# Attention and mixture of experts in one kernel: q, k and v of all batches projected in the run-up and parked in DRAM, unused expert rows cleared by scatters, the experts' middle layer in two banks

## The chip, the cores and the metric

The kernel runs on one core of a Trainium2 chip. The metric is the device time of one execution in microseconds (us). A core has five engines with queues of their own, which meet only at semaphores: TensorE (PE, matmuls into PSUM), VectorE (DVE), ScalarE (ACT, activations), GpSimd (POOL) and SyncE (SP, which here only issues DMAs). PSUM has eight banks of 128 partitions by 512 fp32: `psS` has four, `psM` two, `psV` and `psX` one each.

## What is computed

16 batches of 512 tokens of width 128, 16 heads of 8; 8 experts with hidden size 256, two for each token:

```python
xn = layernorm(x)
q, k, v = split(xn @ Wqkv.T + bqkv)             # 16 heads of width 8
attn = softmax(q @ k.T / sqrt(8)) @ v           # per head
gate = softmax(xn @ gate_w + gate_b); topk_vals, topk_idx = top_k(gate, 2)
h = gelu(xn @ w1 + b1); h = gelu(h @ w2 + b2); expert_out = h @ w3 + b3
ffn = sum(topk_vals * expert_out[topk_idx])     # two experts per token
out = x + attn @ Wo.T + bo + ffn
```

## The kernel before

Everything but the experts' weights is fp32. q and k are split into three bf16 parts each (`split`, L443, on POOL), written to DRAM in nine stacked copies (`write_rows`, L304, six DMAs of 384 KB) and read back as `qstack` and `kstack` (`read_rows`, L326, per four heads), so that one bf16 matmul of 72 rows gives a score as exact as fp32.

**The loop over batches.** A batch is 16 units (`UNITS`), each one block of 128 keys for four heads. In each unit PE makes scores into `psS` (L717 by `quarters`), ACT takes the exponential of two banks at a time (L696), and one unit later PE multiplies with v (L743). Beside this, PE makes the scores of the *next* batch a first time into `psM` and `psX` (`max_tiles`, 64 tiles in a batch) and DVE takes the maximum of each row of them (L982). The negative maximum is split in three (`split_max`, L984), turned and sent through DRAM (`write_max`, `read_max`) into three more rows of `qstack`: the next batch's first score waits for them (`s_mrow`).

**The boundary between two batches** is a list of steps that PE, ACT and DVE walk through in the same order (`between`, L197): the turning of the maxima, the last probs-times-v unit, `xq_turn` (turns the rows of batch b+3), four `out` transposes with a normalisation each on DVE, `q_proj`, `k_proj` (of batch b+3), `v_proj` (of batch b+1), `att_turn`, `wo`. For the projections SP copies the normalised rows (`xq_rows`), keeps the turned rows of a batch in DRAM (`keep_rows`) and loads them again for v (`xvT`). POOL splits q and k of batch b+3 when the boundary is over, and SP writes their rows then.

**Experts.** Tokens are sorted by expert into 72 tiles of 256 slots in DRAM (`xs_d`). POOL scatters every token's row twice (`scatter`, L520, one indirect DMA for 128 rows), paced by `scatter_unit` over the first four batches. Slots that no token takes must not hold stray values, so SP clears all of `xs_d` in the run-up (`clear`, L297, 18 DMAs of 512 KB). In the boundaries of batches 4, 5 and 6 (`MOE0`, `MOE1`) 24 tiles each are worked on: turn the slots' rows (L803, `psS` bank 2), first layer (`up`, bank 0), second layer (`mid`, bank 1), third layer (`down`, bank 3), with a Gelu on ACT behind the first two (L650) in two halves. From batch 7 on POOL gathers each token's two results (`gather`, L527), weighs and adds them (`combine`, L538); SP stores the output.

**Run-up.** x is loaded in four groups of four batches, normalised by DVE (`statistics`, `normalise`, L974), turned on PE; batches 0 to 2 are projected, split and written. The gate's logits of four batches at a time are made by `gate` (L854) on PE, the last of them between the row maxima of batch 0. The routing (`route`, on DVE and POOL) runs beside these maxima, `place_experts` (L1079, on DVE) after them.

Of the kernel before, what the change touches and what calls it, by code (L numbers as in the profile page):

```python
# [35 lines left out]
ETILES = 72  # L36
WCOLS = HID + 2 * HID + 2 * D + D + 4
W2AT, W3AT, B3AT, BIAT = HID, 3 * HID, 3 * HID + 2 * D, 3 * HID + 3 * D
MOE0, MOE1, PER = 4, 7, 24
# [7 lines left out]
def build_block_kernel(nc, x, wq, wk, wv, wo, bq, bk, bv, bo, gate_w, gate_b, wall, ident, tri, iota, prio, out):  # L47

    with ExitStack() as ctx:
# [16 lines left out]
        slots = sb("slots", [P, 2, TILES], U32)  # L66
        etile = sb("etile", [P, ETILES], U32)
        xq_rows = sb("xq_rows", [P, CH, D])
        xqT, xvT = sb("xqT", [P, SEQ]), sb("xvT", [P, SEQ])
# [22 lines left out]
        def blocks(n, count):  # L92
# [4 lines left out]
        first_parts = [parts] + [blocks(4 + SPLITS * g, SPLITS).bitcast(BF16)  # L97
                                 .rearrange("p (s i t) -> p s i t", s=2, i=SPLITS) for g in range(2)]
        first_xT = [xqT, xvT, xqT]
        gate_xT = [blocks(10 + i, 1) for i in range(4)]  # L100
# [4 lines left out]
        zeros = flat(h1)  # L105
# [9 lines left out]
        counts, end, base = xT[0][:, 0:5 * NE], xT[1][:, 0:NE], xT[1][:, NE:2 * NE]  # L115
# [15 lines left out]
        xt_d = nc.dram_tensor("turned_rows", [NB, P, SEQ], F32, kind="Internal").ap()  # L131
# [9 lines left out]
        s_const, s_zero, s_cst, s_zset = sem("s_const"), sem("s_zero"), sem("s_cst"), sem("s_zset")  # L141
# [3 lines left out]
        CLEAR = 8 * P  # L145
# [13 lines left out]
        s_xqrow, s_xqt, s_xq = sem("s_xqrow"), sem("s_xqt"), sem("s_xq")  # L159
        s_keep, s_xvT = sem("s_keep"), sem("s_xvT")  # L160
        s_qp, s_kp, s_qf, s_kf = sem("s_qp"), sem("s_kp"), sem("s_qf"), sem("s_kf")
        s_part, s_rows = sem("s_part"), sem("s_rows")
# [9 lines left out]
        s_scat = [sem(f"s_scat{i}") for i in range(4)]  # L172
# [12 lines left out]
        GATES_FIRST = 11  # L185
# [8 lines left out]
        AUX_MOE = ["max_turn", "v_proj", "pv_last", "xq_turn", "q_proj", "k_proj",  # L194
                   "out0", "out1", "out2", "out3", "att_turn", "wo"]

        def between(b, moe):  # L197
            if not moe:
                return [(a, None) for a in AUX if (has_qk(b) or a not in ("xq_turn", "q_proj", "k_proj"))
                        and (has_next(b) or a not in ("max_turn", "v_proj"))]  # L200
            aux = [(a, None) for a in AUX_MOE]
            steps = aux[0:3] + [("slot_turn", 0), aux[3], ("slot_turn", 1), ("up", 0)] + aux[4:6]
            aux = aux[6:]
# [24 lines left out]
        def turned_out(c, moe):  # L228

            return (psV[:, :], psM[:, 1, :], psM[:, 0, :], psX[:, :])[c] if moe else psS[:, c, :]  # L230

        def settle(eng):

            eng.sem_inc(s_settled, 1)

# [7 lines left out]
        SEGMENTS = (0, 4, 8, 12, NB)  # L243
# [16 lines left out]
        def combine_unit(g):  # L260
            return max(UNITS * MOE1 + PACE * g + 7, UNITS * (g + 1) + 1)

        def steps_of(b, u):
            now = UNITS * b + u
            return [(g, 2 * (now - combine_unit(g))) for g in range(NB - 1)
                    if isinstance(b, int) and 0 <= now - combine_unit(g) < CH]
# [15 lines left out]
        def _(sp):  # L282
# [14 lines left out]
            def clear(first, last):  # L297

                for r in range(first * CLEAR, last * CLEAR, CLEAR):
                    sp.dma_start(xs_d[r:r + CLEAR, :].rearrange("(p r) d -> p (r d)", p=P)  # L300
                                 .rearrange("p (i k) -> p i k", i=2),
                                 zeros[:, None, :].to_broadcast([P, 2, SEQ])).then_inc(s_zero, 16)

            def write_rows(g, pair, par, parts=parts):  # L304
# [7 lines left out]
                for i in range(SPLITS):  # L312
                    for side in range(2):
# [4 lines left out]
                            .then_inc(s_rows, 16)  # L318

            def keep_rows(g, src):  # L320

                sp.wait_ge(s_xq, g + 1)
                settle(sp)
                sp.dma_start(xt_d[bass.ds(g, 1)].rearrange("b p t -> (b p) t"), src[:, :]).then_inc(s_keep, 16)

            def read_rows(par, q):  # L326
                for side, stack in ((0, qstack), (1, kstack)):
# [26 lines left out]
            sp.wait_ge(s_zset, 1)  # L354
            clear(0, 6)
            for g in range(3):
                if g:
# [831 lines left out]
```

## Time and profile before

| | |
|---|---|
| time, median of 3 runs | 1214.69 us (1212.25 to 1216.21) |
| the profiled execution | 1216.45 us, its span 1214.6 us |
| busy: PE, DVE, ACT, POOL | 1108.6 us (91%), 836.5 (69%), 696.9 (57%), 511.4 (42%) |
| chain that ended last, by engine | PE 82%, DVE 12%, ACT 2%, POOL 1%, DMA 1%, SP's queue 1% |
| moved by DMA | 191.20 MB, mean 157 GB/s |

The profile is one execution, read by the hardware profiler; times in it count from the start of the span. A group of instructions on one line of the code has a busy time, a mean for one, and the idle time of its engine just ahead of it with the releaser that ended it. Matmul ends are modelled, so the distance between the starts of two matmuls says more than their length. The granted clock of PE (PEclk) is 1.00 at 2.4 GHz and 0.50 at 1.2 GHz.

### The profile page before, as it was taken

The numbers are of one execution on the slowest core, as the hardware profiler recorded it, in microseconds if no ns is written. First come the engines' busy times: TensorE is split into PE (matmuls) and PEld (weight loads), VectorE is DVE, ScalarE is ACT, GpSimd is POOL, SyncE is SP. The second block draws the span as 40 slices with busy tenths as digits, with TensorE's granted clock in tenths as the row PEclk, the third lists the DMA queues.
The fourth block names the chain that finished last, engine by engine and source line by source line (L and its number), as shares of the span: only waits on it lengthen the run. The fifth ranks groups of instructions, "written<-read, shape, count | busy, mean of one in ns | idle before, by whom it ended". The sixth has DMA issues, their size and how long they took to land.

```text
span 1214.6 us, 30422 instructions
## 1 busy us (share of the span) xinstructions
PE 1108.6 (91%) x12577; PEld 600.1 (49%) x12578; DVE 836.5 (69%) x1618; ACT 696.9 (57%) x932; POOL 511.4 (42%) x606
## 2 busy tenths in 40 slices
PE   3286898999999999999999999999999999999985
PEld 2131343434446887378854888343444444344332
DVE  5988878898895224922277222979889897898920
ACT  2120566676676445754467444767667676676764
POOL 5702877877722000020000100656667666674421
PEclk9665799999999999999999999999999999999998
DMA  7891245364574775557763774636545364363100
GB/s 261 275 293 56 58 121 166 112 207 139 163 234 115 222 223 182 168 158 224 223 212 94 203 224 154 177 101 181 168 105 183 89 200 150 103 191 93 37 22 10
DMA packets 137242, 191.20 MB, mean 157 GB/s; under 512 B 13536, under 2 KB 107488, under 8 KB 137056
## 3 DMA queue, kind: packets, MB, share of 16 engines
q1 hardware_dynamic: 128912, 172.46, 47.7%
q0 software_dynamic: 8192, 16.79, 4.7%
q8 instruction: 100, 1.64, 0.6%
q14 instruction: 38, 0.31, 0.1%
HBM read 111.87 MB, written 73.92 MB: 153 GB/s over the span
## 4 chain that ended last, share of the span: by engine, by line
PE 82%; DVE 12%; ACT 2%; issue 1%; POOL 1%; DMA 1%; SPq 1%; POOLq 0%; DVEq 0%
PE psV L743 17%; PE psS L717 17%; PE psM L717 12%; PE psS L821 10%; PE psS L831 6%; PE psX L717 6%; PE psS L811 5%; DVE mx L982 5%; DVE xn L974 2%; PE psS L803 1%; PE psV L792 1%; ACT probs L696 1%; PE psM L772 1%; PE psS L784 1%; PE psM L765 1%
## 5 line engine op out<-in xcount | busy, mean ns | idle before, releaser
L696 ACT ACTIVATE probs<-psS 128x1024 f32<-128x1024 f32 x512 | 494.5, 1021 | 182.9 <-PE psS L717 181.5
L982 DVE TENSOR_REDUCE mx<-psM 128x1 f32<-128x512 f32 x688 | 447.7, 683 | 18.8 <-PE psM L717 7.6
L717 PE MATMUL psS<-qstack,kstack 75*32 75x512 bf16 x4096 | 310.1, 381 | 7.7 <-DMA qstack<-max_rows 5.2
L717 PE MATMUL psM<-kstack,qstack 72*32 72x512 bf16 x2752 | 262.4, 394 | 12.6 <-DVE mx L982 12.5
L743 PE MATMUL psV<-probs,v_s 128*32 128x512 f32 x2048 | 269.5, 602 | 0.6 <-ACT probs L696 0.6
L982 DVE TENSOR_REDUCE mx<-psX 128x1 f32<-128x512 f32 x336 | 229.1, 682 | 6.0 <-PE psX L717 1.7
L650 ACT ACTIVATE h<-psS,w_e 128x256 f32<-128x256 f32 x288 | 120.7, 470 | 151.1 <-PE psS L821 149.4
L533 POOL DMA_INDIRECT w_e<-slot_outs,slots x128 | 121.8, 952 | 141.9 <-ACT probs L696 107.5
L717 PEld LDWEIGHTS psM<-kstack,qstack 72*32 72x32 bf16 x2752 | 73.3, 96 | 193.9 <-DVE mx L982 133.2
L717 PEld LDWEIGHTS psS<-qstack,kstack 75*32 75x32 bf16 x4096 | 106.3, 97 | 114.9 <-ACT probs L696 20.4
L1029 DVE COPY xT<-psS 128x256 f32<-128x256 f32 x72 | 30.6, 424 | 169.6 <-PE psS L803 169.6
L523 POOL DMA_INDIRECT slot_rows<-xn,slots x128 | 123.0, 961 | 38.7 <-issue 31.9
L717 PE MATMUL psX<-kstack,qstack 72*32 72x512 bf16 x1344 | 135.6, 393 | 3.2 <-DVE mx L982 3.2
L821 PE MATMUL psS<-h,w_e 128*128 128x256 f32 x576 | 136.2, 379 | 0.0
L821 PEld LDWEIGHTS psS<-h,w_e 128*128 128x128 f32 x576 | 104.1, 190 | 12.6 <-ACT h L650 1.4
L560 POOL TENSOR_TENSOR xres<-xres,bo_s 128x512 f32<-128x512 f32 x16 | 20.7, 1296 | 204.5 <-DMA xres<-in_x 204.3
L549 POOL TENSOR_SCALAR w_e<-w_e,gate 128x128 f32<-128x128 f32 x128 | 45.2, 370 | 102.9 <-ACT probs L696 40.8
L743 PEld LDWEIGHTS psV<-probs,v_s 128*32 128x32 f32 x2048 | 61.1, 111 | 48.7 <-ACT probs L696 1.8
L831 PE MATMUL psS<-w_e,h 128*128 128x128 f32 x576 | 81.7, 285 | 0.1
L717 PEld LDWEIGHTS psX<-kstack,qstack 72*32 72x32 bf16 x1344 | 35.9, 96 | 85.0 <-DVE mx L982 51.3
L452 POOL TENSOR_SCALAR parts<-qk_f 128x512 bf16<-128x512 f32 x28 | 17.3, 619 | 139.9 <-issue 125.1
L811 PE MATMUL psS<-xT,w_e 128*128 128x256 f32 x288 | 74.0, 379 | 0.0
(149 smaller groups left out, 863.9 us busy)
## 6 DMA issues: line engine op xcount, KB each, us to landing
w_e<-in_wall SPq DMA_DIRECT2D x72, 578.0 KB, 4.1
stack_rows<-parts SPq DMA_DIRECT2D x84, 384.0 KB
qstack<-stack_rows SPq DMA_DIRECT2D x64, 288.0 KB
kstack<-stack_rows SPq DMA_DIRECT2D x64, 288.0 KB
slot_rows<-h SPq DMA_DIRECT2D x18, 512.0 KB, 9.5
xs<-slot_rows SPq DMA_DIRECT2D x72, 128.0 KB, 3.9
slot_outs<-ys SPq DMA_DIRECT2D x72, 128.0 KB, 4.0
stack_rows<-probs SPq DMA_DIRECT2D x12, 384.0 KB
```

The lines of the kernel that those rows point to most:

```text
L523: pool.indirect_dma_start(out=xs_d, out_offset=bass.IndirectOffsetOnAxis(ap=slots[:, k, t:t + 1], axis=0), in_=xn[:, t, :], in_offset=None ...
L533: pool.indirect_dma_start(out=gathered[g % 2][:, CH * k + c, :], out_offset=None, in_=ys_d, in_offset=bass.IndirectOffsetOnAxis(ap=slots[: ...
L549: pool.tensor_scalar(rows[:, c, :], rows[:, c, :], (gate1, gate2)[k][:, t:t + 1], 0.0, ALU.mult, ALU.add).then_inc(s_weigh, 1)
L650: act.activation(dst[:, c, :], psS[:, bank, c * SLOT:(c + 1) * SLOT], ACT.Gelu, bias=w_e[t % WBUFS][:, at + c:at + c + 1]).then_inc(done, 1)
L696: act.activation(probs[:, u % CH, 2 * half:2 * half + 2, :], psS[:, 2 * half:2 * half + 2, :], ACT.Exp, scale=SCALE).then_inc(s_exp, 1)
L717: mm = pe.matmul(dst[32 * n:32 * (n + 1), :], lhsT[:, 32 * n:32 * (n + 1)], rhs, start=True, stop=True, tile_position=(0, 32 * n))
L743: mm = pe.matmul(psV[32 * j:32 * (j + 1), :], v_s[par][:, kc, at:at + 32], probs[:, u % CH, j, :], start=(kc == 0 and not second), stop=(k ...
L811: mm = pe.matmul(psS[:, 0, c * SLOT:(c + 1) * SLOT], w[:, c * P:(c + 1) * P], xT[t % 2][:, :], start=True, stop=True)
L821: mm = pe.matmul(psS[:, 1, c * SLOT:(c + 1) * SLOT], w[:, at:at + P], h1[:, k, :], start=(k == 0), stop=(k == 1))
L831: mm = pe.matmul(psS[:, 3, c * P:(c + 1) * P], h2[:, k, c * P:(c + 1) * P], w[:, at:at + D], start=(k == 0), stop=(k == 1))
L982: dve.reduce_max(mx[:, c, col:col + 1], max_banks[(CH * h + c) % 3], AX.X).then_inc(s_mx, 1)
L1029: dve.tensor_copy(xT[t % 2][:, :], psS[:, 2, 0:SLOT]).then_inc(s_xT, 1)
```

## The change

q, k and v of all 16 batches are projected in the run-up. `AHEAD_OF_MAX`, `BESIDE_MAX` and `BEHIND_MAX` write out the order in which PE and ACT turn, gate and project: all turns and gates and six projections ahead of the row maxima of batch 0, twenty steps between them, three batches behind them. Batches 0 to 2 go to `split` directly as before; of the others q with k and v are parked in DRAM (`park_qk`, `park_v`) and loaded again by SP in batch b for batch b+3 and b+1. v's bias is added by POOL (`place_v`) in place of DVE. `xq_turn` and the three projections leave the boundary; the `out` transposes go into `psV`, `psM` and `psX` in all batches.

The 18 clearing DMAs go. DVE works out which slots stay unused, and POOL clears these by 16 more scatters (`scatter_spare`) after the tokens' scatters. The scatters are spread over four and a half batches, the experts move to batches 5 to 7, and the output of a batch waits for its own scatters (seven segments in place of four). Gathers come every 7 units in place of 8, and a combine that would begin in the last four units of a batch begins with the next.

`split` and the six DMAs of `write_rows` move from after the boundary into the batch (POOL at unit 6, SP after unit 11). The rows of ones in `kstack` come by DMA in place of two memsets on POOL. In the experts `mid` becomes `mid0` and `mid1` in banks 1 and 3 with the slot turn between them, `down` moves to bank 2, which the slot turn uses too, and the waits on the Gelus are per half.

```diff
-MOE0, MOE1, PER = 4, 7, 24
+MOE0, MOE1, PER = 5, 8, 24
+        AHEAD_OF_MAX = [("turn", 0), ("q", 0), ("k", 0), ("turn", 1), ("v", 0), ("deviation", 1), ("q", 1), ("k", 1),
+                        ("turn", 2), ("v", 1), ("q", 2), ("k", 2), ("turn", 3), ("v", 2), ("gates", 0),
+                        ("deviation", 2)] + project(3) + [("logits", 0)] + \
+            quads_of("turn", 4, 8) + [("gates", 1), ("deviation", 3)] + project(4) + [("logits", 1)] + \
+            quads_of("turn", 8, 12) + [("gates", 2)] + project(5) + [("logits", 2)] + \
+            quads_of("turn", 12, 16) + [("gates", 3), ("q", 6), ("logits", 3)]
+        BESIDE_MAX = [("k", 6), ("v", 6)] + sum([project(g) for g in range(7, 13)], [])
+        BEHIND_MAX = sum([project(g) for g in range(13, NB)], [])
+        ROUTED = (3, 5, 6, 7, 8, 10)
-        AUX = ["max_turn", "pv_last", "xq_turn", "out0", "out1", "out2", "out3", "q_proj", "v_proj",
-               "att_turn", "k_proj", "wo"]
+        AUX = ["max_turn", "pv_last", "out0", "out1", "out2", "out3", "att_turn", "wo"]
...
-                steps.append(("mid", t))
+                steps.append(("mid0", t))
+                if t + 2 < PER:
+                    steps.append(("slot_turn", t + 2))
+                steps.append(("mid1", t))
                 if t + 1 < PER:
                     steps.append(("up", t + 1))
-                if t + 2 < PER:
-                    steps.append(("slot_turn", t + 2))
...
-        SEGMENTS = (0, 4, 8, 12, NB)
+        SEGMENTS = (0, 1, 2, 3, 4, 8, 12, NB)
-        PACE = 8
+        PACE = 7
         def scatter_unit(t):
-            return 3 + t * 12 // 16 if t < UNITS else UNITS - 1 + (t - UNITS) * 47 // 48
+            return 2 + 70 * t // TILES
+        def spare_unit(k):
+            return 72 + k // 2
         def gather_unit(g):
-            return UNITS * MOE1 + PACE * g
+            return UNITS * MOE1 + PACE * g + 2
         def combine_unit(g):
-            return max(UNITS * MOE1 + PACE * g + 7, UNITS * (g + 1) + 1)
+            at = max(gather_unit(g) + 7, UNITS * (g + 1) + 1)
+            return at if at % UNITS < 12 else at - at % UNITS + UNITS
...
+            def park_qk(g):
+                sp.wait_ge(s_qf, g + 1)
+                sp.wait_ge(s_kf, g + 1)
+                sp.dma_start(qk_d[g], qk_out[g % 3].rearrange("p s t -> p (s t)")).then_inc(s_park_qk[g % 3], 16)
...
                 if has_qk(b):
-                    sp.wait_ge(s_xqt, b + 3)
-                    sp.dma_start(xq_rows[:, :, :], xn[:, bass.ds(CH * (b + 3), CH), :]).then_inc(s_xqrow, 16)
+                    sp.wait_ge(s_part, 8 * (b + 3))
+                    sp.wait_ge(s_park_qk[(b + 3) % 3], 16 * ((b + 3) // 3))
+                    sp.dma_start(qk_f[:, :, :].rearrange("p s t -> p (s t)"), qk_d[b + 3]).then_inc(s_qk_in, 16)
...
                         sp.wait_ge(s_st, 2 * UNITS * b + 2 * CH * (q + 1))
                         read_rows(par, q)
+                        if q == 2 and has_qk(b):
+                            write_rows(b + 3, i + (par + 3) // 2, 1 - par)
...
+                    if u == 2 and has_next(b):
+                        place_v(b + 1)
+                    if u == 6 and has_qk(b):
+                        split(b + 3)
...
                     if kind == "slot_turn":
                         pe.wait_ge(s_xs[t % XBUFS], landed)
-                        if t:
+                        if t == 1:
                             pe.wait_ge(s_xT, n)
+                        elif t:
+                            pe.wait_ge(s_xT, n)
+                            pe.wait_ge(s_y, AHEAD + n - 2)
...
-                    elif kind == "mid":
-                        pe.wait_ge(s_h1, 2 * n + 2)
+                    elif kind in ("mid0", "mid1"):
+                        c = int(kind[3])
                         if t:
-                            pe.wait_ge(s_h2, 2 * n)
+                            pe.wait_ge(s_h2, 2 * n - 1 + c)
+                        for k in range(2):
+                            if c == 0:
+                                pe.wait_ge(s_h1, 2 * n + k + 1)
+                            at = W2AT + k * HID + c * P
+                            mm = pe.matmul(psS[:, MID_BANKS[c], 0:SLOT], w[:, at:at + P], h1[:, k, :],
+                                           start=(k == 0), stop=(k == 1))
...
-            for h in range(HEADS):
-                gate(GATES_FIRST + h)
-                max_tiles(0, 0, 0, CH * h, CH * (h + 1))
+            for kind, g in AHEAD_OF_MAX:
+                run_up(kind, g)
+            for n in range(4 * HEADS):
+                max_tiles(0, 0, 0, n, n + 1)
+                while done < (n + 1) * len(BESIDE_MAX) // (4 * HEADS):
+                    run_up(*next(beside))
...
             step("max_turn", None, -1, 1)
+            for kind, g in BEHIND_MAX:
+                run_up(kind, g)
+            pe.wait_ge(s_qf, NB)
+            pe.wait_ge(s_kf, NB)
...
             def scattered(b):
-                if is_moe[0]:
-                    scattered_all(dve)
-                else:
-                    dve.wait_ge(s_scat[0], 2 * 16 * CH * (SEGMENTS[1] - SEGMENTS[0]))
+                first = SEGMENTS[segment(b)]
+                dve.wait_ge(s_scat[segment(b)], 2 * 16 * CH * (SEGMENTS[segment(b) + 1] - first))
```

## Rows read from the trace of the kernel before

**Rows 1.** The chain that ended last, whole span: start, us, what
```profile
170.51 1.90 DVE mx L982 x3
...
225.12 1.90 DVE mx L982 x3
...
373.90 1.90 DVE mx L982 x3
...
796.99 1.90 DVE mx L982 x3
...
1105.04 1.90 DVE mx L982 x3
```

**Rows 2.** Timeline of the run-up and batch 0: start, us, engine, line, out<-in [idle before]
```profile
12.47 4.19 DVE L974 TENSOR_SCALAR xn<-xn,small 128x128 f32<-128x128 f32 x16
...
20.63 0.69 ACT L668 ACTIVATE qk_f<-psM,bq_s 128x512 f32<-128x512 f32 x1 [2.10 <-PE psM L844]
...
67.00 1.29 DVE L982 TENSOR_REDUCE mx<-psM 128x1 f32<-128x512 f32 x2 [1.78 <-PE psM L717]
...
114.81 0.68 DVE L982 TENSOR_REDUCE mx<-psM 128x1 f32<-128x512 f32 x1
...
123.51 1.04 PE L717 MATMUL psS<-qstack,kstack 75*32 75x512 bf16 x8 [5.23 <-DMA qstack<-max_rows]
...
184.46 0.69 DVE L1024 TENSOR_TENSOR xn<-psV,xres 128x512 f32<-128x512 f32 x1 [5.27 <-DMA slot_rows<-xn,slots]
```

**Rows 3.** Timeline of PE at three boundaries: ends of batches 2, 13 and 14
```profile
278.06 1.06 PE L743 MATMUL psV<-probs,v_s 128*32 128x512 f32 x8
...
284.90 0.61 PE L717 MATMUL psS<-qstack,kstack 75*32 75x512 bf16 x8
...
1108.37 1.07 PE L743 MATMUL psV<-probs,v_s 128*32 128x512 f32 x8
...
1115.16 0.62 PE L717 MATMUL psS<-qstack,kstack 75*32 75x512 bf16 x8
...
1157.88 1.06 PE L743 MATMUL psV<-probs,v_s 128*32 128x512 f32 x8
...
1165.51 1.05 PE L717 MATMUL psS<-qstack,kstack 75*32 75x512 bf16 x16
```

**Rows 4.** Timeline of DVE, splitting the maxima at the ends of batches 2 and 12
```profile
276.66 0.20 DVE L988 TENSOR_SCALAR mparts<-mx 128x64 bf16<-128x64 f32 x1
...
1056.05 1.21 DVE L988 TENSOR_SCALAR mparts<-mx 128x64 bf16<-128x64 f32 x1
```

**Rows 5.** Timeline of the experts after batch 4: lead-in, then starts of three tiles
```profile
377.22 1.16 PE L772 MATMUL psM<-wv_s,xvT 128*128 128x128 f32 x8
...
380.83 1.28 ACT L650 ACT_TABLE_LOAD   x1
...
452.09 1.89 PE L821 MATMUL psS<-h,w_e 128*128 128x256 f32 x8
...
455.90 1.89 PE L821 MATMUL psS<-h,w_e 128*128 128x256 f32 x8
...
459.83 1.89 PE L821 MATMUL psS<-h,w_e 128*128 128x256 f32 x8
```

**Rows 6.** Windows: stretch, length, busy us per engine (count), PEclk, DMA share, GB/s
```profile
80.00:90.00 10.00, 8.84 (x64) 2.24 (x56) 8.37 (x18) 2.51 (x3) 1.21 (x2) 0.50 1.05 387
...
296.00:300.00 4.00, 4.00 (x64) 1.60 (x60) 4.00 (x8) 3.27 (x4) 3.07 (x4) 1.00 0.99 313
...
1160.00:1161.00 1.00, 1.00 (x7) 1.00 (x6) 0.65 (x3) 0.00 (x0) 0.00 (x0) 0.50 0.00 0
```

**Rows 7.** Groups of instructions, 233 to 283 us: busy, mean ns, idle before
```profile
L523 POOL DMA_INDIRECT slot_rows<-xn,slots x33 | 31.7, 960 | 9.9 <-issue 8.2 <-ACT probs L696 1.4 <-POOL parts L459 0.3
...
L459 POOL TENSOR_TENSOR parts<-qk_r,parts 128x512 bf16<-128x512 f32 x2 | 2.3, 1162 | 0.2
```

**Rows 8.** Timeline of SP's queue, end of batch 3
```profile
328.23 0.32 SPq L335 DMA_DIRECT2D max_rows<-mT  x1
```

More of the change, by code:

```diff
@@ L197, in between @@
         def between(b, moe):
+            aux = [(a, None) for a in AUX if has_next(b) or a != "max_turn"]
             if not moe:
[L199 to L203, printed above, removed]
+                return aux
@@ L295, in _ @@
                              x_v[b:b + 2].rearrange("b p k -> p b k")).then_inc(s_x[b // 4], 16)
[L297 to L302, printed above, removed]
+            for stack in kstack:
+                sp.wait_ge(s_kones, 1)
+                sp.dma_start(stack[STACK:SROWS, :, :], mT[0:SPLITS, None, :].to_broadcast([SPLITS, HEADS, SEQ])) \
+                    .then_inc(s_kones, 16)
             def write_rows(g, pair, par, parts=parts):
@@ new lines, in _ @@
+            for g in range(1, 4):
+                park_v(g)
+            park_qk(3)
+            rows_written(sp, 0)
+            for q in range(HEADS // QUAD):
+                read_rows(0, q)
+            for g in range(4, 6):
+                park_qk(g)
+                park_v(g)
+            write_rows(1, 0, 1, first_parts[1])
+            for g in range(6, 8):
+                park_qk(g)
+                park_v(g)
+            write_rows(2, 1, 0, first_parts[2])
+            rows_written(sp, 1)
@@ L597, in body @@
                             scatter(t)
+                    for k in range(SPARE):
+                        if spare_unit(k) == now:
+                            paced(now)
+                            scatter_spare(k)
                     for g in range(NB):
@@ new lines, in routing @@
+            def routing(n):
+                if n == 0:
+                    act.wait_ge(s_gshift, 1)
+                    act.activation(ex, shifted, ACT.Exp).then_inc(s_gexp, 1)
+                else:
+                    act.wait_ge(s_rank, 1)
+                    for dst, i in ((wide[0], 0), (wide[1], 1), (wide[2], 1)):
+                        act.activation(dst, psS[:, i, :], ACT.Copy).then_inc(s_ranked, 1)
+            deviation(0)
+            for n, (kind, g) in enumerate(RUN_UP):
+                run_up(kind, g)
+                if n in ACT_ROUTING:
+                    routing(ACT_ROUTING.index(n))
@@ L866, in gate @@
                     for j in range(4):
-                        mm = pe.matmul(psV[32 * j:32 * (j + 1), :], gw_s[:, :], gate_xT[j], start=True, stop=True,
-                                       tile_position=(0, 32 * j))
+                        mm = pe.matmul(psV[32 * j:32 * (j + 1), :], gw_s[:, :], turned[4 * g + j], start=True,
+                                       stop=True, tile_position=(0, 32 * j))
                     mm.then_inc(s_logit, 1)
-                if 4 < g <= NB + 1 and g % 4 == 1:
-                    four = g // 4 - 1
-                    pe.wait_ge(s_lt, four + 1)
-                    if four:
-                        pe.wait_ge(s_lread, four)
+                elif kind == "logits":
+                    pe.wait_ge(s_lt, g + 1)
+                    if g == 3:
+                        pe.wait_ge(s_gx, NB - 1)
@@ new lines, in _ @@
+            beside = iter(BESIDE_MAX)
+            done = 0
+            for n in range(4 * HEADS):
+                if n < 3:
+                    pe.wait_ge(s_lread, n + 1)
+                max_tiles(0, 0, 0, n, n + 1)
+                while done < (n + 1) * len(BESIDE_MAX) // (4 * HEADS):
+                    run_up(*next(beside))
+                    done += 1
+                if n == 4 * RANK_HEAD + 3:
+                    pe.wait_ge(s_cst, 1)
+                    pe.wait_ge(s_pick, 1)
+                    pe.wait_ge(s_gx, NB)
+                    pe.wait_ge(s_lread, NB // 4)
+                    for i, m in enumerate((tri_b, ones_b)):
+                        mm = pe.matmul(psS[:, i, :], m, pair_b, start=True, stop=True)
+                    mm.then_inc(s_rank, 1)
```

434 lines of the change are left out of this document (220 added, 214 removed).

## The prediction

> **What bounds the kernel now.** The busy line of the page puts TensorE (PE) first and VectorE (DVE) second, but not where. So take the chain of work that ended last, at one mark that comes once a batch: the last three row maxima. Their distances are the batch periods [rows 1]. From batch 1 to batch 4 (225.12 to 373.90) three plain batches take 49.6 us each. From batch 4 to batch 7 (373.90 to 796.99) the three with experts take 141.0 each. From batch 7 to batch 13 (796.99 to 1105.04) six plain ones take 51.3 each, 10.4 us more in all than at 49.6. Batch 1 (170.51 to 225.12) takes 54.6, 5.0 too much. Batch 0 runs 47.0 from its first score (123.51 in [rows 2]) to its mark; a plain batch needs 39.4 there (its first score at 284.90 in [rows 3] is two periods less 10.2 ahead of 373.90), so it loses 7.6. The run-up is everything before 123.51.
>
> Then ask of each stretch what ends last. At a plain boundary [rows 3] 6.84 us pass from the last probs-times-v unit to the next batch's first score (278.06 to 284.90), though PE does q, k, v and a turn of rows in between. At the end of batch 13, where only v is left to project, 6.79 us pass: the chain of copy, transpose, normalising on DVE, transpose back, copy and output projection sets this time, and the projections lie in its gaps. At the end of batch 12 the first step of splitting the maxima takes 1.21 us on DVE instead of 0.20 [rows 4], while GpSimd (POOL) is combining; batches 1 to 3 have no combines. In the experts [rows 5] a tile takes 3.81 us, and one that also transposes an attention output takes 3.93.
>
> **The change, part by part.** The profiled execution took 1216.45 us, its span is 1214.6; the median of the runs is 1214.69, so what comes out of the sum is scaled by 0.9986.
>
> *Projections out of the batches.* Gain at plain boundaries: the 0.05 us between two batches of [rows 3], so 0. What comes in: two loads per batch (512 KB and 256 KB) on SP's queue, where two of 256 KB go, and on POOL one addition of v, of the kind that takes 1.16 [rows 7]; hidden as long as POOL keeps up (below).
>
> *Run-up.* The maxima used to begin at 67.00, after three of four normalisations [rows 2]. Now all sixteen batches are turned and gated, and six projected, ahead of them. DVE is freed of a wait for the first v, of POOL's two long kstack memsets and of two splits that ran beside it. By its own operations (normalising 4.19 from 12.47 [rows 2], the statistics of each further group estimated at as much, three more of both, 3 us for the one split left beside it) the last normalisation ends at 46. After it four turns, a gate group, a projection and the logits follow, at about 0.7 us per ScalarE (ACT) copy [rows 2] and as much PE: maxima from about 55 (51 if nothing waits, 68 at half clock). The maxima with the routing between them took 47.8 to the last, at 114.81, bounded by DVE. 20 projections at about 1 us of PE each (v: 1.16 in [rows 5]) go beside them; the maxima's own 256 matmuls cost some 18 at full clock (64 in 8.84 us at half [rows 6]). PE fits, and they end near 104. Then come three more batches of projections ahead of the first score: nine at about 1 us, partly with the copies behind them, and the splitting of the maxima: 12 us, where 8.7 passed between 114.81 and 123.51. First score near 116: -7.5. Bounds: -15 if nothing waits, +8 at half clock. DMA: 18 clears of 0.5 MB go, 9.4 MB; 13 parked q/k of 0.52 MB and 15 parked v of 0.26 MB come, 10.7 MB. With rows written three times and read twice (2.36 MB each) 22.5 MB are left from 30 us on; at 300 GB/s [rows 6] that is 75 us, done near 105: hidden, but close.
>
> *Batches 0 and 1.* Batch 1 lost its 5.0 because the addition into xn waited 5.27 us for the scatters of four batches [rows 2]; now it waits for its own batch's four tiles, paced into its first units: -5 (bounds -5.3 and -1). Batch 0 loses 7.6 to the placing of experts on DVE and a cold PE; the ranking now ends with the maxima and the placing runs beside the last projections, but gets six small steps more: -3.6 (bounds -6 and +1).
>
> *POOL.* Scatters cost 0.96 and some 0.30 between each [rows 7]: 128 of them 161 us, 16 for the spare rows 20, five splits of eight operations up to 1.16 (about 8 each), ten additions: some 233 of the 248 us of batches 0 to 4. It fits with a lag of some 5 us. The split starts at unit 6 (18 us into a batch), behind that unit's scatters, and ends 28 to 33 us in; SP asks for it at 30. Cost 0; 10 if the lag reaches SP.
>
> *Combines kept out of a batch's last four units.* Six boundaries, batches 7 to 12, lose 10.4 in all [rows 1, 4]. With the new pace the combines begin in units 0 to 10; one, in batch 11, may still run into the end. -9 (bounds -10.4 and 0).
>
> *Experts.* The lead-in [rows 5]: v (1.16) no longer stands ahead of the last probs-times-v unit; the table load of 1.28 no longer stands behind the turned rows' copy on ACT, up to 0.6 (a copy), I take 0.5; the middle layer starts on the first half of h1, a Gelu earlier, about 0.4. -2.0 per batch. The tile: two more transposes (0.2 to 0.3 by the eight such passes of v) made it only 0.12 longer, so PE waited about 0.1 for ACT in each plain tile. With the middle layer in two banks ACT starts its second pair of Gelus half a layer earlier and that wait goes: 18 tiles at 0.11 are 2.0, the last tile 0.2. 4.2 per batch, -12.6 in all. Bounds: -17 if the tile falls below PE's present sum; 0 if the new wait (the slot transpose shares a bank with the last layer's result and waits for its addition) gives all back.
>
> *TensorE's clock.* At the end of batch 14, with only v beside the chain, the granted clock fell to 0.50, the 1.2 GHz level [rows 6], and the boundary took 7.63 (1157.88 to 1165.51 in [rows 3]), 0.8 more than in batch 13, with the same work. All twelve plain boundaries will look like these two. Half of them at 1 us: +6 (bounds 0 and +13).
>
> The end of the last batch is left as it was: 0.
>
> Sum: -7.5 -3.6 -5.0 -9.0 -12.6 +6.0 = -31.7; 1216.45 - 31.7 = 1184.75, scaled 1183.
>
> **The rivals.**
> *The run-up stays cold.* From 80 to 90 us the granted clock was 0.50 with PE busy 8.84 of 10 [rows 6]. Should that hold beside the maxima, their 18 + 20 us of PE become 76 where DVE needs 48; cold half the way it is 14 more: 1197. Against it: PE in the loop, as dense, has full clock (1.00 from 296 to 300 us).
>
> *The clock falls at every plain boundary and stays low into the first units.* There PE has no slack against DVE; 12 times 2 us is 24 instead of 6: 1201. For it: batch 14. Against: batch 13. The Trainium skill, "TensorE: Matmul & The Clock Gate", Part 4, says that transposes don't count as activity for the clock, and what is left at a boundary is mostly transposes. By that rule all twelve would fall; the trace agrees in one batch of two.
>
> *SP's queue, slower than before.* Writing the rows of batch b+3 (six DMAs, 2.36 MB, 8 to 9 us at 300 GB/s) used to run at a batch's start; it now stands after unit 11, ahead of the row maxima that the next batch's first score waits for. Those were issued at 328.23 [rows 8], 43.3 into the batch, 6.3 ahead of the next score. If the split ends by 33 us the rows are through by 43 and nothing is late. It decides from a split end of 36; at 40 each of ten boundaries (batches 0 to 4, 8 to 12) is 5 us late: +50, 1233. The Trainium skill, "DMA: Bandwidth & Descriptors", section on queues, rings and completion order, has each DMA engine take a queue's descriptors in ring order, so the maxima could not overtake the rows; no row here shows an overtaking.
>
> *The experts don't get faster*, because PE's own sum, not ACT, sets the tile: 1183 + 12 = 1195.
>
> **How the numbers follow.** Forecast 0.56; cold run-up 0.16; clock at every boundary 0.11; experts as before 0.09; SP's queue 0.08. The likeliest time is 1183. Below, the run-up at -15, the experts at -17 and no clock fall would give 1165 and with the bounds of batch 0 some 1163; 1164 is the low end. Above, the cold cases and the near end of SP's case are taken in with 1207. About 0.3% (3.6 us) is what a measurement of this kernel can tell from no change. SP's case is slower; of the rest 0.04 is kept for gains that cancel: faster 0.88, the same 0.04, slower 0.08.
>
> **What would show it.** Marks of plain batches 49.6 to 50.6 apart all through; 136.8 with experts, tiles at 3.7; first maximum near 55, first score near 116; no step of 1.2 us in splitting maxima; no wait for scatters in batch 1. Wrong would be: a first score that waits for the row maxima's DMA in plain batches, PEclk at 0.5 beside the maxima of the run-up, expert tiles still at 3.8, or ACT waiting for parked rows in batch 0.

## The result, and the profile after

The changed kernel is slower: 1237.73 us median (4 runs, 1223.92 to 1243.58) where the kernel before took 1215.45 beside it. The ratio of 1.010, with a 95% interval of 1.007 to 1.014, is that of its two faster runs alone (1223.92 and 1232.89); the other two had a lower mean clock (0.93 instead of 0.94 and 0.95) and count as slow. Forecast were 1183. The profiled execution took 1232.89 us, its span is 1231.1, 16.5 more than before.

The marks of [rows 1] in the chain that ended last (start, us, what; here of batches 0, 1, 5, 8 and 14, since the experts now follow batches 5 to 7):

```profile
167.44 1.90 DVE mx L1078 x3
218.70 1.90 DVE mx L1078 x3
...
436.49 1.90 DVE mx L1078 x3
...
846.94 1.90 DVE mx L1078 x3
...
1167.64 1.90 DVE mx L1078 x3
```

Batch 0 ends 3.1 sooner than before and batch 1 takes 51.3 instead of 54.6. The three batches with experts take 410.45, 136.8 each as forecast, 12.6 less than before. But the four plain periods between 218.70 and 436.49 take 54.4 each and the six after the experts 53.5, where 49.6 to 50.6 were forecast. These ten take 32.1 more than the ten plain periods of the kernel before; another 3.4 are lost behind the last mark, where 63.5 us pass instead of 60.0. Together they are all of the loss.

One plain end, the one after batch 3, on TensorE (timeline: start, us, engine, line, operation, out<-in, count, idle time ahead and what ended it), to be held against [rows 3]:

```profile
331.04 1.06 PE L839 MATMUL psV<-probs,v_s 128*32 128x512 f32 x8
332.82 0.44 PE L865 MATMUL psV<-ident_s,ot 128*128 128x128 f32 x2 [0.72 <-ACT ot L716]
...
335.39 0.66 PE L804 MATMUL psV<-ident_s,att 128*128 128x128 f32 x4 [1.48 <-DVE att L1108]
336.73 1.57 PE L873 MATMUL psV<-wo_s,ot 128*128 128x128 f32 x8 [0.69 <-ACT ot L719]
338.23 1.04 PE L810 MATMUL psS<-qstack,kstack 75*32 75x512 bf16 x8
```

From the last probs-times-v unit to the next score 7.19 us pass, only 0.35 more than in [rows 3]. The chain of the end is what it was; three gaps of 0.72, 1.48 and 0.69 us now stand where TensorE did the projections. What is lost comes behind it. The same stretch in windows (stretch, length, busy us per engine and count, granted clock, DMA share, GB/s):

```profile
334.00:336.00 2.00, 0.61 (x4) 0.42 (x4) 1.24 (x6) 0.00 (x0) 1.39 (x3) 1.00 0.55 111
336.00:338.00 2.00, 1.31 (x9) 1.27 (x8) 0.00 (x0) 0.60 (x1) 1.60 (x2) 0.83 0.94 237
338.00:340.00 2.00, 2.00 (x22) 0.70 (x25) 0.93 (x2) 0.67 (x1) 0.00 (x0) 0.50 1.03 327
...
344.00:346.00 2.00, 2.00 (x16) 0.45 (x12) 0.69 (x1) 1.02 (x1) 0.80 (x2) 0.50 0.10 33
346.00:348.00 2.00, 2.00 (x28) 0.73 (x24) 1.29 (x2) 0.19 (x1) 1.67 (x3) 0.61 0.10 33
348.00:350.00 2.00, 2.00 (x36) 0.75 (x32) 1.58 (x3) 1.75 (x2) 0.87 (x1) 1.00 0.10 33
```

At 337 the granted clock falls to 0.50, the 1.2 GHz level, and stays there for some 10 us, although TensorE is busy all the time (2.00 of 2.00) in the first units; it is TensorE that sets the pace there, so a period takes 4.8 more. Call this a fall, and an end with no experts behind it a plain end. Windows of 1 us over the whole trace show a fall behind 11 of the 12 plain ends, nine times for 10 us or longer, some 106 us at 0.50 in all. In the kernel before five plain ends had one (batches 0, 7, 9, 11 and 14), for 3.4 us each.

The run-up and the experts (rows that answer [rows 2] and [rows 5]):

```profile
55.99 1.29 DVE L1078 TENSOR_REDUCE mx<-psM 128x1 f32<-128x512 f32 x2 [5.38 <-PE psM L810]
...
108.68 0.68 DVE L1078 TENSOR_REDUCE mx<-psM 128x1 f32<-128x512 f32 x1
...
121.47 0.61 PE L810 MATMUL psS<-qstack,kstack 75*32 75x512 bf16 x8
...
127.15 0.62 PE L810 MATMUL psM<-kstack,qstack 72*32 72x512 bf16 x4 [3.98 <-DVE mx L1078]
...
178.72 0.69 DVE L1115 TENSOR_TENSOR xn<-psV,xres 128x512 f32<-128x512 f32 x1 [3.39 <-PE psV L873]
...
451.82 1.03 PE L907 MATMUL psS<-h,w_e 128*128 128x256 f32 x4
...
455.52 1.03 PE L907 MATMUL psS<-h,w_e 128*128 128x256 f32 x4
...
459.23 1.03 PE L907 MATMUL psS<-h,w_e 128*128 128x256 f32 x4
```

First maximum at 56, last at 108.7, first score at 121.5, then a wait of 3.98 for DVE's first maximum of the next batch. The addition into xn no longer waits for scatters. Tiles take 3.70 to 3.71.

### The profile page after: what moved, and what is told of

It reads as the page before. It is cut to its first block, busy times and chain, and to the rows that moved or that the text cites. A ratio compares the mean times of both kernels' runs of the same rounds, so it can differ in the third digit from the quotient of the medians.

```text
span 1231.1 us, 30289 instructions
## 1 busy us (share of the span) xinstructions
PE 1129.2 (92%) x12514; PEld 599.7 (49%) x12514; DVE 819.5 (67%) x1611; ACT 708.1 (58%) x932; POOL 533.4 (43%) x637
## 4 chain that ended last, share of the span: by engine, by line
PE 84%; DVE 9%; ACT 3%; DMA 2%; issue 1%; POOL 1%; SPq 0%; POOLq 0%; DVEq 0%; ACTq 0%
PE psS L810 18%; PE psV L839 17%; PE psM L810 13%; PE psS L907 10%; PE psX L810 6%; PE psS L920 5%; PE psS L896 5%; DVE mx L1078 4%; PE psV L873 2%; PE psS L888 1%; DVE att L1108 1%; ACT probs L789 1%; PE psS L942 1%; PE psS L938 1%; PE psV L804 1%
## 5 line engine op out<-in xcount | busy, mean ns | idle before, releaser
L810 PE MATMUL psS<-qstack,kstack 75*32 75x512 bf16 x4096 | 329.9, 403 | 2.0 <-ACT probs L789 1.7
L839 PE MATMUL psV<-probs,v_s 128*32 128x512 f32 x2048 | 275.6, 615 | 0.6 <-ACT probs L789 0.6
L810 PE MATMUL psM<-kstack,qstack 72*32 72x512 bf16 x2752 | 267.8, 403 | 9.0 <-DVE mx L1078 9.0
L907 PE MATMUL psS<-h,w_e 128*128 128x256 f32 x576 | 147.6, 380 | 1.7 <-ACT h L724 1.7
L601 POOL TENSOR_TENSOR v_s<-v_f,bv_s 128x512 f32<-128x512 f32 x16 | 20.6, 1285 | 268.1 <-DMA v_f<-v_rows 267.8
L729 ACT ACTIVATE h<-psS,w_e 128x256 f32<-128x256 f32 x144 | 68.2, 473 | 111.7 <-PE psS L907 111.7
L1127 DVE TENSOR_TENSOR ys<-psS,w_e 128x256 f32<-128x256 f32 x72 | 30.5, 424 | 133.4 <-PE psS L920 133.4
L907 PEld LDWEIGHTS psS<-h,w_e 128*128 128x128 f32 x576 | 98.4, 190 | 10.7 <-ACT h L724 2.9
L724 ACT ACTIVATE h<-psS,w_e 128x256 f32<-128x256 f32 x144 | 60.3, 470 | 27.9 <-PE psS L896 27.9
L920 PE MATMUL psS<-w_e,h 128*128 128x128 f32 x576 | 75.9, 275 | 0.0
L920 PEld LDWEIGHTS psS<-w_e,h 128*128 128x128 f32 x576 | 74.2, 192 | 2.8
```

The costliest lines, as they stand in the source:

```text
L724: act.activation(h1[:, c, :], psS[:, 0, c * SLOT:(c + 1) * SLOT], ACT.Gelu, bias=w_e[t % WBUFS][:, BIAT + c:BIAT + c + 1]).then_inc(s_h1, 1)
L729: act.activation(h2[:, c, :], psS[:, MID_BANKS[c], 0:SLOT], ACT.Gelu, bias=w_e[t % WBUFS][:, BIAT + 2 + c:BIAT + 3 + c]).then_inc(s_h2, 1)
L810: mm = pe.matmul(dst[32 * n:32 * (n + 1), :], lhsT[:, 32 * n:32 * (n + 1)], rhs, start=True, stop=True, tile_position=(0, 32 * n))
L839: mm = pe.matmul(psV[32 * j:32 * (j + 1), :], v_s[par][:, kc, at:at + 32], probs[:, u % CH, j, :], start=(kc == 0 and not second), stop=(k ...
L907: mm = pe.matmul(psS[:, MID_BANKS[c], 0:SLOT], w[:, at:at + P], h1[:, k, :], start=(k == 0), stop=(k == 1))
L920: mm = pe.matmul(psS[:, 2, c * P:(c + 1) * P], h2[:, k, c * P:(c + 1) * P], w[:, at:at + D], start=(k == 0), stop=(k == 1))
```

## The experiments

The theory: without the projections TensorE stands idle at a plain end, the granted clock falls for that and stays low into the first units. The rival: the parked rows (their loads, the row writes, GpSimd's split) disturb the end.

**Nine matmuls that nobody reads, in the three gaps.**

```diff
+            def fill(b, moe, count):
+                if has_next(b) and not moe:
+                    for n in range(count):
+                        pe.matmul(psS[:, 3, 0:P], wq_s[:, :], wk_s[:, :], start=True, stop=True)
...
                     pv_unit(b, par, UNITS - 1)
+                    fill(b, moe, 2)
...
                 elif kind == "att_turn":
+                    fill(b, moe, 5)
...
                 elif kind == "wo":
+                    fill(b, moe, 2)
```

> The changed kernel with nine matmuls that nobody reads (128 columns each, weights against weights, into a score bank that is free there) in the three gaps of TensorE at each of the 11 plain batch ends that have a successor: two behind the last pv, five ahead of the turn of att, two ahead of the output projection. The outputs are unchanged. Theory one (the taken projections left TensorE idle there, and the granted clock falls to its lower level for that): the clock stays at 1.00 from the turn of att into the first units, the marks of plain batches stand 49.6 to 50.6 us apart, and the time is the changed kernel's 1233 to 1238 less some ten times 4.7, so 1187 to 1192. Theory two (the low clock comes from the parked rows: the reads and writes of q, k and v in DRAM, or GpSimd's split, disturb the batch end): the clock falls as before the filler, marks 54 apart, 1233 to 1240. If the filler lies on the path, up to 9 x 0.27 = 2.4 us are added to each of 11 ends, 27 in all.

Measured: 1184.07 (1183.26 to 1186.89), 0.974 of the kernel before (0.971 to 0.978). Behind all twelve plain ends that have the filler the clock stays at 1.00, and the marks of plain batches stand 49.5 to 49.9 apart. Those of batches 0, 5, 8 and 14:

```profile
166.93 1.90 DVE mx L1086 x3
...
415.23 1.90 DVE mx L1086 x3
...
825.23 1.90 DVE mx L1086 x3
...
1122.87 1.90 DVE mx L1086 x3
```

Five rows of TensorE at the end of batch 3 and one window behind it:

```profile
319.35 1.06 PE L839 MATMUL psV<-probs,v_s 128*32 128x512 f32 x8
320.34 0.71 PE L848 MATMUL psS<-wk_s,wq_s 128*128 128x128 f32 x4
...
322.06 1.28 PE L848 MATMUL psS<-wk_s,wq_s 128*128 128x128 f32 x10
323.71 0.65 PE L804 MATMUL psV<-ident_s,att 128*128 128x128 f32 x4 [0.37 <-DVE att L1116]
...
326.14 0.61 PE L810 MATMUL psS<-qstack,kstack 75*32 75x512 bf16 x8
```

```profile
328.00:330.00 2.00, 2.00 (x36) 0.79 (x32) 2.00 (x4) 2.00 (x3) 0.96 (x1) 1.00 0.99 330
```

The end takes 6.79 us, so none of the filler lies on the path, and 328 to 330 has much the same DMA share as the changed kernel's 338 to 340 at 0.50 (0.99 and 1.03). So the parked rows are not the cause: with them in place, more work on TensorE takes the falls away. The spans differ by 49.7.

**The other way round: the kernel before with its projections cut short.**

```diff
-                    pe.matmul(psM[:, 1, :], wq_s[:, :], xqT[:, :], start=True, stop=True).then_inc(s_qp, 1)
+                    pe.matmul(psM[:, 1, 0:32] if plain(b) else psM[:, 1, :], wq_s[:, :], xqT[:, 0:32] if plain(b) else xqT[:, :], start=True, stop=True).then_inc(s_qp, 1)
...
-                    for c in range(CH):
+                    for c in range(1 if plain(b) else CH):
```

> The kernel before, with the q, k and v projections at the plain batch ends cut from 512, 512 and 4 x 128 columns to 32, 32 and 128: most of q, k and v of batches 3 to 4 and 8 to 15 is then left out (old contents of the banks stand in), everything else, the DMAs included, is as in the kernel before. Theory one: TensorE loses some 2.8 us of work at each plain end, the clock falls there and stays low for some 10 us, 4.7 us at most of 11 ends: 1215 + 30 to 50, so 1245 to 1265 if the batch end itself is not shorter, 1230 to 1250 if the work taken out shortens it by 1 us. Theory two (parked rows): no fall beyond the five seen in the kernel before, 1200 to 1215.

Measured: 1230.41 (1228.36 to 1237.89), 1.013 of the kernel before (1.008 to 1.018), at the lower edge of what was expected. The DMAs are those of the kernel before, and the clock now falls behind 11 of 12 plain ends. But six of these falls last 3.4 us and five 6.8 to 10.2, some 65 us in all instead of 106. `xq_turn` was left in, so some work stayed at each end; whether the falls are shorter for that is not shown.

**Other doses and another kind of work**, each the first diff with other counts: transposes, `pe.transpose(psS[:, 3, 0:P], wq_s[:, :], ident_s[:, :])`, 3, 8 and 3 of them; matmuls 0, 5, 0; then 2, 0, 2; then 0, 2, 0.

> As the filler of nine matmuls, but fourteen transposes through the identity (0.17 us each by the rows, 2.3 us in all against 2.4) in the same three gaps: three, eight, three. It tells whether the idle time or the kind of work counts. If idle time alone brings the clock down: the time is that of the matmul filler, near 1187 to 1192. If transposes don't hold the clock up: marks 54 apart at most batch ends, 1225 to 1240.

> Only the five matmuls ahead of the turn of att (1.3 us in the longest gap, 1.48 us). If the longest gap is what brings the clock down: near 1190. If the sum of TensorE's work at the batch end counts: in between, with falls at some of the 11 ends, 1200 to 1220. If the parked rows are the cause: 1233 to 1240.

> The changed kernel with the filler only in the two shorter gaps of the batch end: two matmuls behind the last pv and two ahead of the output projection (4 x 0.27 = 1.1 us), the longest gap (1.48 us, ahead of the turn of att) left empty. If the one long gap brings the clock down: falls at most ends, 1225 to 1240. If the sum of TensorE's work around the end decides: few falls, 1185 to 1200.

> As before, but two matmuls (0.54 us) alone, ahead of the turn of att, so that 0.9 us of the longest gap stay. If the longest gap decides, a gap of 0.9 is no longer than those that the five-matmul filler left behind the last pv (0.72) and ahead of the output projection (0.69): near 1186 to 1192. If the sum decides, half of the dose of four: falls at some of the 11 ends, 1200 to 1230.

A matmul of the filler takes 0.26 us by the rows above (five in 1.28), a transpose 0.15 (fourteen in 2.08). The last column counts the falls behind the 12 plain ends in the one profiled execution of each kernel:

| filler at each end | its length, us | median, us (lowest to highest) | plain ends with a fall |
|---|---|---|---|
| none (the change) | 0 | 1237.73 (1223.92 to 1243.58) | 11 |
| two matmuls in the longest gap | 0.5 | 1225.97 (1210.34 to 1231.18) | 10 |
| four in the other two gaps | 1.0 | 1212.39 (1201.83 to 1220.36) | 6 |
| five in the longest gap | 1.3 | 1185.92 (1184.75 to 1193.81) | 1 |
| nine in all three | 2.3 | 1184.07 (1183.26 to 1186.89) | 0 |
| fourteen transposes in all three | 2.1 | 1185.43 (1182.82 to 1192.73) | 0 |

The profiled execution of the third row is the slowest of its ten. The more of the gaps is filled, the fewer ends have a fall. It is not the longest gap alone: left empty, it goes with six falls; shortened from 1.48 to 1.04 us, with ten. The wide ranges of the middle rows go with the mean granted clock of the executions, 0.948 to 0.971 in the third row, so the falls are not the same in each. At this dose transposes hold the clock up as matmuls do; whether one does as much as the other is not shown, since 1.3 us of matmuls are nearly enough.

**Combines put back into unit 15.**

```diff
-            return at if at % UNITS < 12 else at - at % UNITS + UNITS
+            return at if at % UNITS < 12 else at - at % UNITS + 15
```

> The nine-matmul filler, with the combines that the change defers from the last four units of a batch to the next one put into unit 15 instead, as in the kernel before: those of batches 9, 10, 12 and 13. Theory (the combines on GpSimd hold DVE's split of the maxima and its steps at the end, priced at 9 us for six ends): +1.0 to 2.0 us at each of these 4 ends, 1184 plus 4 to 8, so 1188 to 1192, and the marks there 50.6 to 51.6 apart. Rival (the combines cost nothing, those ends were long for the projections): marks stay 49.5 to 49.9, 1184.

Measured: 1191.17 (1189.27 to 1193.42), as expected in size, but for the most part not for the expected reason. The span of the profiled execution is 10.2 longer than that of the filler alone. The six periods after the experts sum to 298.9, where the filler alone has 297.6: the periods behind the ends of batches 9 and 13, where DVE's split of the maxima met a combine, are 50.30 and 50.31 instead of 49.90 and 49.49; those behind the ends of 10 and 12 are as before. Another 1.4 is lost in batches 1 to 8. The rest, 7.5, is the run-up, where the clock was 0.50 from 75 to 120 us:

```profile
75.00:80.00 5.00, 5.00 (x23) 1.36 (x20) 4.80 (x9) 0.69 (x1) 1.68 (x2) 0.50 0.95 241
...
110.00:115.00 5.00, 5.00 (x27) 1.09 (x26) 2.16 (x4) 1.53 (x3) 0.00 (x0) 0.50 0.00 0
```

Batch 0's mark stands at 174.46 there, against 166.93 with the filler alone, where the clock fell only from 84 to 100. This edit doesn't touch the run-up. In the changed kernel and with the other fillers, whose run-up is the same code, the profiled executions have 17 to 48 us at 0.50 between 74 and 124 us. The other three executions of this version have no trace.

**Twenty-five matmuls beside the row maxima of the run-up.**

```diff
             for n in range(4 * HEADS):
+                if n <= 50 and n % 2:
+                    pe.matmul(psS[:, 1, 0:P], wq_s[:, :], wk_s[:, :], start=True, stop=True)
                 max_tiles(0, 0, 0, n, n + 1)
```

> The nine-matmul filler, and 25 more matmuls of 128 columns, one ahead of every second of the first 50 row-maxima tiles of the run-up, where the clock of the nine-matmul kernel is 0.50 from 85 to 101 us and the q, k and v projections of later batches take 2.0 us on the path. Theory (too little work on TensorE beside DVE's reductions): the clock stays at 1.00, the last maximum ends some 4 to 5 us sooner (109.3 to about 104.5), the first score too: 1179 to 1181. Rival: the 25 matmuls (6.7 us) sit on the path, since TensorE sets the pace there: 1185 to 1191. Or the clock falls in spite of them: 1184 to 1188.

Measured: 1184.77 (1182.65 to 1186.54), no gain. The clock is 1.00 from 55 to 120 us, and the first score comes at 118.20 instead of 121.22. But then TensorE stands still:

```profile
118.20 0.61 PE L810 MATMUL psS<-qstack,kstack 75*32 75x512 bf16 x8
...
125.56 0.62 PE L810 MATMUL psM<-kstack,qstack 72*32 72x512 bf16 x4 [5.66 <-DVE mx L1088]
```

DVE is still placing experts until 124.9; the clock falls in this wait and stays at 0.50 until some 136. The expectation missed that the stretch is bounded by DVE.

**GpSimd's ranking scan held back until DVE has placed the experts**, on the nine-matmul kernel and on the one with the 25.

```diff
+                pool.wait_ge(s_etile, 1)
                 a, b_, n = wide[2], wide[3], 1
```

> The nine-matmul filler, with GpSimd's ranking scan (17 operations, 109 to 126 us in the nine-matmul kernel) held back until DVE has placed the experts. There DVE's placing takes 14.0 us (112.35 to 126.35) beside GpSimd, six of its small steps 0.9 to 1.1 us, and then the row maxima of batch 1 begin at 126.3, 5 us behind the first score (121.22), with TensorE waiting 4.08. Theory (the placing is slowed by GpSimd's work at the same time and sets when batch 0 gets going): the placing takes 6 to 8 us, ends near 119, the wait of 4 goes, batch 0's mark stands 3 to 5 us sooner than 166.9, 1179 to 1181. Rival (the steps are that long by themselves, or batch 0 is bound by something else): mark at 166 to 167, 1184. If the scan, 10 us later, holds up the scatters and the split of batch 3: some us more at the ends of batches 0 to 2, 1186 to 1195.

> The same with the 25 matmuls beside the maxima of the run-up, which alone brought the first score from 121.22 to 118.20 and the time nowhere (1184.8), since DVE's placing ended at 124.9 and TensorE waited 5.66 us for it. Theory (the placing beside GpSimd ate what the warm run-up won): now both show, first score near 118, placing done by 117 to 118, batch 0's mark at 160 to 162, 1176 to 1179. Rival: 1184.

Measured: 1193.31 (1185.16 to 1194.01) and 1184.48 (1183.41 to 1185.14). In the first the run-up was at 0.50 from 75 to some 120 in the profiled execution (its last maxima at 114.79), so the second is the one to read. Two of DVE's steps there, and the same two in the nine-matmul kernel, beside GpSimd:

```profile
111.35 0.17 DVE L1187 COPY xT<-xT 128x16 f32<-128x16 f32 x1
...
113.00 0.17 DVE L1199 TENSOR_TENSOR xT<-xT 128x8 f32<-128x8 f32 x1
```

```profile
114.60 1.11 DVE L1184 COPY xT<-xT 128x16 f32<-128x16 f32 x1
...
118.72 1.11 DVE L1196 TENSOR_TENSOR xT<-xT 128x8 f32<-128x8 f32 x1
```

The placing takes 7.2 us instead of 14.0, and batch 0's last unit begins at 160.78. All of it is lost at the next step:

```profile
159.97 4.51 SPq L351 DMA_DIRECT2D stack_rows<-parts  x6
164.53 1.41 SPq L376 DMA_DIRECT2D max_rows<-mT  x1
170.03 0.26 SPq L381 DMA_DIRECT2D qstack<-max_rows  x1
```

```profile
174.06 1.04 PE L811 MATMUL psS<-qstack,kstack 75*32 75x512 bf16 x8 [6.42 <-DMA qstack<-max_rows]
```

GpSimd's split of batch 3 now ends at 159.8, 42.6 us behind the first score of batch 0 instead of 32.4, and the row maxima stand behind the six row writes.

**Row writes behind the row maxima on SP's queue:** in batch 0, then in all batches, then in batches 0 to 4 (shown).

```diff
                             read_max(b + 1, 1 - par)
+                            if b < MOE0:
+                                write_rows(b + 3, i + (par + 3) // 2, 1 - par)
...
-                        if q == 2 and has_qk(b):
+                        if q == 2 and has_qk(b) and b >= MOE0:
```

> The kernel with the late ranking scan and the warm run-up, with the six row writes of batch 3 put behind the row maxima on SP's queue (in batch 0 alone). There the placing took 7.2 us (109.64 to 116.82) and batch 0's last unit began at 160.78, 10 us sooner than with the filler alone, but the first score of batch 1 came at 174.06, behind 6.42 us of waiting: GpSimd's split ended at 159.8, the six writes were issued from 159.97 to 164.5, and the row maxima, issued at 164.53 behind them, landed only by 170. Theory (the queue's order sets this wait): the maxima go out near 161.5, the wait goes to 0 to 1 us, later marks stand 6 to 8 us sooner than 217.0, and the time is 1184.5 less 6 to 9: 1175 to 1179. Rival (the maxima wait for the split or the load on the DMA engines, wherever they stand in the queue): 1182 to 1185.

> The kernel with the late ranking scan and the warm run-up, with the six row writes put behind the row maxima on SP's queue in every batch, not in batch 0 alone. With batch 0 alone the wait left batch 0's end (first score right behind the output projection, mark of batch 0 at 156.56) and came back one batch later: row writes issued at 208.43, the maxima at 213.31 behind them, 4.99 us of waiting at 222.15, the clock at 0.50 after it, and no gain in all (1183.9). Theory (GpSimd, some 10 us late with the scan, ends each split late, and the queue's order makes the next batch pay until it has caught up): without the row writes ahead of the maxima no end of batches 0 to 4 waits, the mark of batch 2 stands near 255.7 instead of 265.15, and the time is 1174 to 1177. Rival (the lateness of GpSimd comes out somewhere else, in the scatters that the output addition waits for or in rows that come too late): 1180 to 1185.

> The same with the row writes behind the maxima in batches 0 to 4 alone, and ahead of them, as in the changed kernel, from the expert batches on. With them behind in every batch the waits in batches 0 to 4 went (mark of batch 5 at 407.70, where the filler alone has 415.23) but each expert batch took 9 us more (146.4, 144.7 and 145.8 instead of 136.7), since the loads of the slots' rows stood behind the row writes on SP's queue (three waits of TensorE, 19.8 us). Theory: mark of batch 5 near 408, experts at 136.7, 1174 to 1178. Rival (the 7.5 us come out of a wait in the expert batches in any order): 1182 to 1185.

Measured: 1183.91, 1205.68 and 1176.71. With batch 0 alone the wait moved to batch 1 (4.99 us, the mark of batch 2 at 265.15). With all batches that mark stands at 256.28, but TensorE's longest waits are then for the experts' rows:

```profile
PE psS L897 <- DMA xs<-slot_rows: 19.8, 3, 6.8
```

(us in all, times, longest). With the row writes moved in batches 0 to 4 alone both waits are gone. Its marks of batches 0, 5 and 8:

```profile
157.06 1.90 DVE mx L1091 x3
...
408.08 1.90 DVE mx L1091 x3
...
817.97 1.90 DVE mx L1091 x3
```

This version takes 0.969 of the kernel before (0.968 to 0.971), 1175.95 to 1177.92, the fastest of all; batch 0's mark is 13.4 sooner than in [rows 1] and the experts keep 136.6. One long period is left, the 52.07 behind the end of batch 2: beside GpSimd DVE's first step of splitting the maxima took 1.98 us there (0.20 in [rows 4]), TensorE waited 2.68 us for the split, and the clock fell for 3.4 us in spite of the nine matmuls:

```profile
261.73 0.38 PE L861 MATMUL psX<-ident_b,mparts 128*48 128x128 bf16 x4 [2.68 <-DVE mparts L1104]
```

## Why the prediction was wrong

**TensorE's clock: the step that failed.** The prediction had the mechanism, and gave it 6 us; a rival had 24. It came to 49: 1231.1 against 1181.4 with the filler, less 0.5 that batch 0's mark differs. "All twelve plain boundaries will look like these two" (the ends of batches 13 and 14 in [rows 3]) was false. Those two ends still held v's projection, 1.16 us of TensorE's work; the change leaves none. By the table of doses 1.0 us makes the difference between eleven falls and six, so the rows nearest to the new state were a good deal busier than it. Nor was batch 14 the only end with a fall in the kernel before: those of batches 0, 7, 9 and 11 had one with all three projections in place, which the prediction did not look for. Beyond that the price was wrong: 0.8 us is what a fall of 3.4 us cost at the end itself [rows 3], but behind an empty end it lasts 10.2 and costs 4.8, mostly in the units, which the rival had put at 2. Against the rival it was held that batch 13 had no fall; the same argument, with the same flaw. The Trainium skill, "TensorE: Matmul & The Clock Gate", Part 4, on transposes not counting as activity in the way that matmuls do, pointed to the larger loss; but in these runs they did count, for with fourteen transposes in the gaps no plain end had a fall.

**"Gain at plain boundaries 0" was right** for the path: 6.79 us with the filler, 6.84 in [rows 3]. But work was costed at nothing because it lay in gaps, and not asked was what it did there. It kept the clock up.

**Run-up and batch 0: -11.1 forecast, -3.1 measured.** The first maximum came at 56 (55 forecast). The maxima ended at 109.4 instead of 104, and the first score was forecast at 116 and came at 121.5. The clock was at 0.50 for some 14 us beside the maxima, but that is the smaller part: with it at 1.00 all the way (the 25 matmuls) they ended at 107.8 and the first score came at 118.2. Why the rest is late is not shown. What weighed more on batch 0 was not in the sum: DVE's placing of experts took 14 us beside GpSimd's scan. With a warm run-up, the scan held back and the row writes moved, the 11.1 are there, and 2.3 more. The cold run-up, a rival at +14, happened in some executions of other versions and cost 7.5 in one that was profiled.

**Batch 1: -5.0 forecast**; -3.3 in the changed kernel, whose end of batch 0 has a fall, and -5.1 (49.51) with the filler. The scatter wait is gone, as forecast.

**Combines: -9 forecast.** With the filler the six periods take 297.6 instead of 308.1: -10.4. But the cause was only partly the one named. Three of the six ends before had a fall (periods of 51.9 to 52.0 against 50.7 to 50.9), 1.2 each; that leaves some 1.1 at each, 6.8 in all, for splitting the maxima beside GpSimd. Putting combines back gave 0.4 and 0.8 at the two ends where one met the split.

**Experts: -12.6 forecast, -12.6 measured.** Tiles of 3.70, TensorE almost without a gap. The lead-in from the turning of the maxima to the middle layer went from 6.38 to 4.19: -2.2 for -2.0.

**SP's queue** did not decide in the changed kernel, where the longest wait for the maxima at a plain end is 0.36 us. Its price was about right: a split ending 40 us into the batch was to cost 5, and with the late scan one ending 42.6 us in cost 6.4. The section of the Trainium skill that the prediction names ("DMA: Bandwidth & Descriptors", on queues, rings and completion order) lets a later descriptor finish first, so "could not overtake" went beyond it; here the maxima, issued at 164.53 behind the six writes, were sent on only at 170.03.

The nine-matmul kernel's 1184 beside the forecast of 1183 is partly luck: its clock costs 0 instead of 6, its run-up brings 7.5 less than forecast, and the rest 3 more.

What stays open: why a fall lasts 3.4 us in one place and 10.2 in another with TensorE fully busy in both, and why of ends alike one has it and another not: in the kernel before TensorE waited 2.0 to 2.2 us for the split at the ends of batches 7 to 12, and 7, 9 and 11 had a fall, 8, 10 and 12 none. Open is also why the run-up is cold for longer in some executions than in others; 25 matmuls beside it kept it warm in each profiled execution.

## What to carry to other kernels

Work that lies in the gaps of TensorE's chain is not free to remove: before it is taken out, look at the granted clock behind the nearest place that has as little work as the new state will have, not a little more. Where the gaps can't be used otherwise, a few matmuls that nobody reads added nothing to the path and were worth 4% of the changed kernel's time here. And a gain in a stretch with several engines near their limit shows only when the next two or three waits are taken away with it; the runs that took away one or two of three gained nothing.

## What the runs showed of the hardware

The granted clock stayed at 1.2 GHz for 10 us behind an end with idle gaps of 0.7 to 1.5 us, with TensorE busy throughout; with nine matmuls in these gaps it fell behind none of the twelve plain ends of the profiled execution, and with fourteen transposes neither. The matmuls are no safeguard against a longer wait: at an end where TensorE waited 2.68 us for DVE it fell in spite of them. Some of DVE's steps of 0.17 us on a few columns took 0.9 to 1.1 us while GpSimd worked on two-input operations of 384 to 512 columns, so a chain of small DVE steps doubled (7.2 to 14.0 us); with GpSimd's work held back all were short.
